# Rounding and splitting of the fifth and later weight parts one or two rounds later in the first feed-forward job

### What does this kernel compute?

```python
x = x + 0.5 * ffn(layernorm(x), gate_w, w1, w2, w3, sw1, sw2, sw3)
x = x + attention(layernorm(x), qkv_w, qkv_b, proj_w, proj_b, rel_emb)
x = x + 0.5 * ffn(layernorm(x), gate_w, w1, w2, w3, sw1, sw2, sw3)

def ffn(x):                       # x: 4 x 512 tokens of 128, float32
    comb = top2(softmax(x @ gate_w.T))          # 8 experts, two kept
    y = sum(comb[:, e] * ((silu(x @ w1[e]) * (x @ w3[e])) @ w2[e]) for e in range(8))
    return y + (silu(x @ sw1) * (x @ sw3)) @ sw2
```

### Which lines change?

The rounding and the remainders of parts 5 to 9 (numbers 4 to 8) stand one or two rounds later in the first job. The operations, their sizes and their number are the same.

| part (number) | first used | rounding before, after | remainders before, after |
|---|---|---|---|
| 4 | 7 | 2 and 3, 4 and 5 | 3, 5 |
| 5 | 10 | 5 and 6, 6 and 7 | 6, 7 |
| 6 | 13 | 8 and 9, 9 and 10 | 9, 10 |
| 7 | 16 | 11 and 12, 12 and 13 | 12, 13 |
| 8 | 20 | 14 and 15, 16 and 17 | 15, 17 |

```diff
 LOW_BY_POOL = 3
-LOW_AT = {0: (3,), 3: (4,), 6: (5,), 9: (6,), 12: (7,), 15: (8,)}
-HIGH_AT = {0: [("high", 3, 0), ("high", 3, 1)], 2: [("high", 4, 0)], 3: [("high", 4, 1)], 5: [("high", 5, 0)], 6: [("high", 5, 1)],
-           8: [("high", 6, 0)], 9: [("high", 6, 1)], 11: [("high", 7, 0)], 12: [("high", 7, 1)], 14: [("high", 8, 0)], 15: [("high", 8, 1)]}
+LOW_AT = {0: (3,), 5: (4,), 7: (5,), 10: (6,), 13: (7,), 17: (8,)}
+HIGH_AT = {0: [("high", 3, 0), ("high", 3, 1)], 4: [("high", 4, 0)], 5: [("high", 4, 1)], 6: [("high", 5, 0)], 7: [("high", 5, 1)],
+           9: [("high", 6, 0)], 10: [("high", 6, 1)], 12: [("high", 7, 0)], 13: [("high", 7, 1)], 16: [("high", 8, 0)], 17: [("high", 8, 1)]}
```

### What did one profiled run look like?

One profiled execution on the slowest core, in us unless ns is written; L12 is line 12 of the kernel. 1 busy time (PEld: TensorE's weight loads), 2 busy tenths in 40 slices (PEclk: granted clock), 3 DMA queues, 4 the chain that ended last, 5 costly groups with the idle time before them and its releaser, 6 DMA issues.

```text
span 168.5 us, 3380 instructions; the slowest of 8 cores (165.1 to 168.5 us)
## 1 busy us (share of the span) xinstructions
PE 157.0 (93%) x1109; PEld 132.4 (79%) x1109; DVE 91.4 (54%) x283; ACT 88.5 (52%) x219; POOL 82.3 (49%) x113
## 2 busy tenths in 40 slices
PE   7896899999999999999999499999999899999992
PEld 7695788787788799999986398556776798999980
DVE  1559673659996367455434028888852374333321
ACT  3365666787764246676326252655654454654430
POOL 3652569769776817554631002544330106558650
PEclk9999999999999999999999959999999999999999
DMA  3999991000000000038792799965000000000001
GB/s 85 225 291 326 346 310 68 4 0 4 0 2 0 0 4 0 0 146 328 163 328 108 157 318 252 380 182 206 0 6 0 0 4 0 2 0 4 0 0 31
DMA packets 5872, 18.02 MB, mean 107 GB/s; under 512 B 736, under 2 KB 2016, under 8 KB 5728
## 3 DMA queue, kind: packets, MB, share of 16 engines
q1 hardware_dynamic: 5856, 17.82, 33.4%
HBM read 12.31 MB, written 5.51 MB: 106 GB/s over the span
## 4 chain that ended last, share of the span: by engine, by line
PE 76%; DVE 10%; DMA 5%; ACT 4%; issue 2%; POOL 1%; DVEq 0%; ACTq 0%; POOLq 0%
PE bank L1068 19%; PE bank L1031 10%; PE bank L1035 9%; PE bank L1032 9%; PE bank L1161 6%; PE bank L1183 4%; PE bank L1050 4%; DMA rel_rows<-rl 3%; PE bank L986 3%; PE bank L1148 2%; DVE g L730 2%; DMA x<-x_in 2%; DVE above L692 1%; DVE w_lo L811 1%; PE bank L1093 1%
## 5 line engine op out<-in xcount | busy, mean ns | idle before, releaser
L593 POOL TENSOR_TENSOR g<-g,weight 128x256 f32<-128x256 f32 (+1 forms) x66 | 55.0, 854 | 32.7 <-DVE g L730 18.9
L1031 PE MATMUL bank<-xhi,w_hi 128*128 128x256 f32 (+1 forms) x144 | 54.4, 378 | 2.3 <-DVE g L730 1.2
L865 ACT ACTIVATE th<-bank 128x256 f32<-128x256 f32 (+1 forms) x72 | 29.6, 412 | 39.3 <-PE bank L1035 38.5
L730 DVE TENSOR_TENSOR g<-th,bank 128x256 f32<-128x256 f32 (+1 forms) x66 | 29.5, 453 | 37.5 <-ACT th L865 36.3
L1068 PE MATMUL bank<-g,w 128*128 128x256 f32 (+1 forms) x144 | 46.6, 411 | 0.4 <-POOL g L593 0.4
L1035 PE MATMUL bank<-xlo,w_hi 128*128 128x256 f32 (+1 forms) x144 | 42.6, 296 | 0.0
L1032 PE MATMUL bank<-xhi,w_lo 128*128 128x256 f32 (+1 forms) x144 | 42.6, 296 | 0.0
L1031 PEld LDWEIGHTS bank<-xhi,w_hi 128*128 128x128 f32 x144 | 26.8, 186 | 7.2 <-DVE g L730 2.4
L1032 PEld LDWEIGHTS bank<-xhi,w_lo 128*128 128x128 f32 x144 | 26.9, 187 | 3.1 <-issue 0.2
L1035 PEld LDWEIGHTS bank<-xlo,w_hi 128*128 128x128 f32 x144 | 26.8, 186 | 0.3 <-DVE xlo L662 0.3
L1068 PEld LDWEIGHTS bank<-g,w 128*128 128x128 f32 x144 | 22.4, 189 | 2.2 <-POOL g L593 1.0
(11 more groups left out here) (107 smaller groups left out, 203.5 us busy)
## 6 DMA issues: line engine op xcount, KB each, us to landing
rel_rows<-rl SPq DMA_DIRECT2D x8, 656.0 KB, 6.9
band<-rel_rows SPq DMA_DIRECT2D x8, 656.0 KB, 7.0
band<-w_in SPq DMA_DIRECT2D x4, 384.0 KB, 7.6
sc<-pick_in SPq DMA_DIRECT2D x1, 1024.0 KB, 14.7
w<-w_in SPq DMA_DIRECT2D x2, 384.0 KB, 9.7
band<-w_in SPq DMA_DIRECT2D x1, 512.0 KB, 10.7
w<-w_in SPq DMA_DIRECT2D x1, 512.0 KB, 11.9
band<-w_in SPq DMA_DIRECT2D x1, 448.0 KB, 11.3
```

What stands on the lines that cost most here:

```text
L593: nc.gpsimd.tensor_tensor(gc[0:m, at, 0:w], g[0:m, n % G_RING, 0:w], weight[0:m, UNITS[u][0][0], 0:w], ALU.mult).then_inc(s_gc, 1)
L730: nc.vector.tensor_tensor(to, th[0:m, n % TH_RING, 0:w], h3, ALU.mult).then_inc(s_g, 1)
L865: nc.scalar.activation(th[0:m, n % TH_RING, 0:w], bank[0:m, b1, c1:c1 + w], ACT.Silu).then_inc(s_th, 1)
L1031: mm(out, hi_w[:, cols], hi_x, start=True, stop=False)
```

### How fast was the old version?

| | before |
|---|---|
| time, median of 3 | 170.37 us |
| time of the profiled execution | 170.51 us |
| its span (slowest core, 7) | 168.5 us |
| spans of the eight cores | 165.1 to 168.5 us |
| TensorE matmul busy | 157.0 us, 93% |
| VectorE busy | 91.4 us, 54% |
| ScalarE busy | 88.5 us, 52% |
| GpSimd busy | 82.3 us, 49% |
| chain that ended last | PE 76%, DVE 10%, DMA 5%, ACT 4% |

### What was expected?

TensorE was taken as nearly always busy from about 18 us, so only its first-job waits could pay: 170.37 us less 0.55 us (first gating) and 0.1 us (around 39 us) gave 169.7 us, range 168.8 to 170.8 us.

### What happened to the run time?

New time over old: 1.0126, so slower.

The changed kernel takes 173.61 us (median of 20 runs) against 171.47 us for the kernel before (median of 20), a ratio of 1.0126 with a 95% interval of 1.010 to 1.0151: about 2.1 us slower. Forecast were 169.7 us and a gain. The profiled execution took 173.84 us, its span 171.9 us on core 7.

A forecast was written before the change was run, and what follows sets the result against it.

The forecast's parts named there:

- The comparison at the first gating shrinks by 0.86 us: First job's first gating: comparison into "above" falls from 1.20 to 0.34 us; after give-back by GpSimd's later remainder, 0.55 us gained.
- The 0.41 us wait for GpSimd's weighing at 39 us goes.: Down product around 39 us: its 0.41 us wait goes, as GpSimd's part 8 remainder (1.14 us) comes behind two more weighings.
- VectorE's remainder (1.35 us) out from in front of the gating lets the product at 44.14 us come earlier.: Second job's gating: moving VectorE's 1.35 us remainder from in front brings the 44.14 us product earlier; no separate gain given.
- Part 8's remainder ends near 44.9 us and costs 0.3 us at unit 20.: Up unit 20 needs VectorE's remainder at about 44.3 us; its later end gives back some 0.3 us, leaving net 0.1 us.
- Parts 5 to 7 move inside a stretch where TensorE is full: nothing either way.: Parts 5 to 7 move by one round while TensorE is full; claimed neither gain nor loss.
- The strongest way to the other side: Late remainder at unit 7 or 20: TensorE stands about 1 us each, gains cover half, 171.3 us; over 0.5% slower: 0.16.

### Why was the prediction wrong?

The changed kernel took 1.0126 of the time before (1.010 to 1.0151). The main cause is the move of part 8, the last weight part, and it has two halves that act together: VectorE's remainder of part 8 now stands behind the second job's gating, and the first half of ScalarE's rounding, two rounds later, keeps GpSimd at work beside that gating, so that the gating stays slow. With part 8 put back alone the kernel took 1.0054 of the time before (1.0026 to 1.0081), with part 8 moved alone 1.0119 (1.0037 to 1.020). Undoing in the changed kernel only the first half of the rounding brought the ratio to 1.0037 (1.0007 to 1.0068); undoing only the second half left it at 1.0236 (1.0178 to 1.0294). The remainder's place behind the gating costs little where the gating is fast: with only the two remainders moved and the rounding left, TensorE waited 0.80 us, and the kernel took 0.998 of the time (0.9949 to 1.0012).

How it comes about: GpSimd's remainder of part 8 needs the rounded w1. With the rounding in round 16 instead of 14, GpSimd, which works in the order of the list, stands 2.55 us (1.68 us before) with its weighings behind it. They then run without a gap from 40.28 to 45.15 us, and in that time three or four of VectorE's gating operations take about 1 us each; with the rounding left early, GpSimd pauses there and three of the four take 0.3 us. Three of them took about 1 us in the kernel before as well, beside a GpSimd that was busy from 36.91 to 44.00 us, but there VectorE's remainder was done ahead of them, at 39.44 us. In the changed kernel it stands behind them and ends at 47.38 us, and TensorE stands 1.94 to 2.69 us before up unit 20, on all cores.

Point by point:

- *The comparison at the first gating shrinks by 0.86 us, GpSimd's later remainder gives part of it back within the gating, and 0.55 us is gained.* Right in the shrinking: it fell from 1.20 to 0.36 us. The give-back within the gating was not there: TensorE reached its first spread product 0.79 us sooner. With part 4 alone moved, 0.24 us was lost again later, in rounds 6 to 11 (the down product at 20.77 us had a wait of 0.21 us for GpSimd's weighing), and 0.55 us stayed in the marks (ratio 0.9971, 0.9935 to 1.0007, which the time alone does not tell from no change). That this is the very figure forecast is luck.
- *The 0.41 us wait for GpSimd's weighing at 39 us goes.* Right: the stretch from the gates to that product fell from 2.60 to 2.10 us.
- *VectorE's remainder (1.35 us) out from in front of the gating lets the product at 44.14 us come earlier.* Wrong. The gating began 3.38 us after the second job's gates in both kernels (36.42 to 39.80 us, 36.92 to 40.30 us). The product in front of it needs ScalarE's silu, which had ended at 39.17 us, only 0.27 us before the remainder did, so almost nothing came free. The product that had started 7.72 us after the gates now starts 7.50 us after them on four cores and 8.36 us on four.
- *Part 8's remainder ends near 44.9 us and costs 0.3 us at unit 20.* This is the step that failed: it ended at 47.38 us, and the wait was 1.94 to 2.69 us for 0.3 us. Even with the gating just as in the kernel before, where the operation ahead of the remainder's new place ended at 45.25 us, a remainder of 1.07 us behind it would have ended near 46.3 us (an estimate from these two rows). To end at 44.9 us the gating would have had to come forward by about the 1.35 us taken from in front of it, and it did not come forward at all. Nor did the prediction follow the rounding's move to GpSimd, which decides whether the gating is slow or fast: with the rounding left early, the wait was 0.80 us.
- *Parts 5 to 7 move inside a stretch where TensorE is full: nothing either way.* Wrong. The stretch to the second job's gates grew from 6.80 to 7.48 us, in every kernel that moves them and in no other. In the changed kernel's trace the remainder of part 7 (0.70 us on VectorE at 35.33 us), held until its rounding ended on ScalarE at 35.30 us, stands right in front of the operation that the gates need, and TensorE waits 0.45 us for that. Which of parts 5 to 7 costs how much was not tried one by one. With part 8 in its old place they also made GpSimd's remainder late, and a down product waited 1.12 us for 0.41 us. A full TensorE tells that nothing waits now, not how much slack the other engines have.
- *The strongest way to the other side*, TensorE standing for a late remainder of part 4 or part 8, about 1 us each, 171.3 us. That is the way it went, at part 8 alone, and at 2 to 2.7 us rather than 1 us.

That VectorE and GpSimd hold each other up whole operations at a time was read rightly from one pair of rows; the forecast used it for the gain at the first gating, and at the second only in its way to the other side. The Trainium skill, page "SBUF — State Buffer", section "SBUF: two separate sides", calls the port pair that the two share an exclusive lock, held for a whole instruction, taken on VectorE's side by operations with two SBUF inputs or in a 2-port mode. By that rule the trace agrees: the products that read one operand from PSUM took 0.51 to 0.53 us with GpSimd busy or not, and the comparisons of two SBUF operands in the second gating 0.28 to 0.29 us beside an idle GpSimd and 0.91 to 1.04 us beside a busy one.

### What carries over to other kernels?

Work that is moved behind a string of operations inherits the whole length of that string; ask first what the string itself waits for, since taking 1.35 us out from in front of this one moved its start by nothing. Where a producer (here the rounding) feeds two engines, moving it later moves the work of each consumer too, and with in-order queues everything behind it; follow each consumer to what it will run beside. A string of small VectorE operations has two lengths, one alone and one beside a GpSimd that is busy without a gap; price it at the second wherever GpSimd's queue can fall on it. And keep preparatory work early enough that no in-order engine stands for it: of the moves tried here only that of part 4, away from the first gating, kept a gain in the sum of the marks, 0.55 us, and the time alone does not confirm it.

### What did the runs show of the hardware?

A near tie between the two engines goes either way, and 0.7 us hangs on it. In the changed kernel the gating's first operation and GpSimd's remainder start almost together. The rows of VectorE and of GpSimd on core 0, then on core 7:

```profile
39.92 0.17 DVE L687 TENSOR_SCALAR gl<-gp 128x16 f32<-128x16 f32 x1
...
39.91 1.18 POOL L573 TENSOR_TENSOR w_lo<-band,w_hi 128x448 fp32r<-128x448 f32 x1 [2.53 <-ACT w_hi L840]
```

```profile
40.30 1.16 DVE L687 TENSOR_SCALAR gl<-gp 128x16 f32<-128x16 f32 x1
...
40.28 1.15 POOL L573 TENSOR_TENSOR w_lo<-band,w_hi 128x448 fp32r<-128x448 f32 x1 [2.55 <-ACT w_hi L840]
```

On cores 0, 1, 4 and 5 VectorE's operation takes 0.17 us; on cores 2, 3, 6 and 7 it takes 1.16 or 1.17 us. On all eight it is recorded 10 to 20 ns behind GpSimd's, too close for the rows to tell the two cases apart. These are the same cores that wait 1.94 to 1.96 us and 2.68 to 2.69 us at unit 20. What decides the tie is not shown.

A wait of TensorE can cost again at once, through its clock: it did so on some cores behind waits of 1.94 to 2.70 us. Behind the wait at unit 20, two cores of the changed kernel, one of the kernel with part 8 alone moved and six of the kernel with only the second half of the rounding put back show a mean granted clock of 0.83 or less from 44 to 54 us; none does where the wait was 0, 0.80 or 1.42 us. In core 0 of the changed kernel, whose wait was 1.96 us, the products then follow each other at 0.30 us, on its timeline:

```profile
47.24 0.50 PE L1032 MATMUL bank<-xhi,w_hi 128*128 128x356 f32 x1
47.54 0.50 PE L1033 MATMUL bank<-xhi,w_lo 128*128 128x356 f32 x1
47.83 0.50 PE L1036 MATMUL bank<-xlo,w_hi 128*128 128x356 f32 x1
```

On cores whose clock stayed at 1.00 the distance of two such products is 0.16 us, so this is the lower level, 1.2 GHz for 2.4 GHz. The low spell has a price: from unit 20 to the attention's first projection the changed kernel takes 24.24 and 24.25 us on its two cores with the low spell and 22.62 to 22.65 us on the other six, so 1.6 us more. The Trainium skill, page "TensorE: Matmul & The Clock Gate", section "Part 1: The HAM clock gate (the "warmup" mystery)", gives these two levels for a core that was idle or busy before; by that, the trace agrees. Why some cores with the same wait keep the full clock was not tried. Other low spells, between 95 and 107 us, are in the kernel before as well (four of its eight cores) and were not traced to the change.
